# First query product in its own PSUM bank with one wait per operand, and earlier dummy matmuls on a zeroed tile

## The edit

Three things are edited. The first query product is written as a function of its own: it waits for `wqk_hi` and `xT_hi`, then for `xT_lo`, and then for each half of `wqk_lo` directly ahead of its matmul, with the hi*hi matmuls first. It goes to bank `BO0` in place of `BQ`, and so do the reads of it by ScalarE and VectorE. At the start, VectorE clears a tile `blank`, and TensorE runs 19 matmuls on it as soon as that is done, in place of 14 transposes of the identity tile behind GpSimd; the dummies between the turned weights and `wqk` go from 6 to 4. The number of matmuls in the query product is unchanged, and so are their sizes.

```diff
+        blank = sb("blank", [P, P])
...
+        def q_bank(g):
+            return BO0 if g == 0 else BQ
...
+            def warm_up(count):
+
+                for _ in range(count):
+                    pe.matmul(BO0[:, 0:P], blank[:, :], blank[:, :], start=True, stop=True)
...
+            def first_query():
+
+                x_hi, x_lo = x_pair(0)
+                pe.wait_ge(w_hi_set, C)
+                pe.wait_ge(xT_hi_set, 1)
+                for d in range(C):
+                    cols = slice(d * P, (d + 1) * P)
+                    dst = q_bank(0)[:, d * N:(d + 1) * N]
+                    for k in range(C):
+                        pe.matmul(dst, wqk_hi[:, k, cols], x_hi[:, k, :], start=(k == 0), stop=False)
+                    pe.wait_ge(xT_lo_set, 1)
+                    for k in range(C):
+                        pe.matmul(dst, wqk_hi[:, k, cols], x_lo[:, k, :], start=False, stop=False)
+                    for k in range(C):
+                        pe.wait_ge(w_ready, k + 1)
+                        mm = pe.matmul(dst, wqk_lo[:, k, cols], x_hi[:, k, :], start=False, stop=(k == C - 1))
+                mm.then_inc(q_made, 1)
...
+            pe.wait_ge(blank_set, 1)
+            warm_up(19)
             pe.wait_ge(ident_set, 1)
-            keep_busy(14)
             pe.wait_ge(qk_in, 32)
             for e in range(C):
                 turn_weight(wq_s, wq_ps[e], (e,))
                 turn_weight(wk_s, wk_ps[e], (e,))
-            keep_busy(6)
+            keep_busy(4)
             query_weights((BZ0[:, 0:D], BV[:, 0:D]))
             pe.wait_ge(vo_in, 32)
             turn_weight(wv_s, wv_ps, range(C))
             keep_busy(6)
-            pe.wait_ge(w_hi_set, C)
-            query(0, 0)
+            first_query()
...
-                act.activation(flat(qT_hi), q_ps[:, :], ACT.Copy).then_inc(q_hi_set, 1)
+                act.activation(flat(qT_hi), q_bank(c)[:, :], ACT.Copy).then_inc(q_hi_set, 1)
...
-                low(flat(qT_lo), q_ps[:, :], flat(qT_hi)).then_inc(q_lo_set, 1)
+                low(flat(qT_lo), q_bank(c)[:, :], flat(qT_hi)).then_inc(q_lo_set, 1)
...
+            dve.memset(blank[:, :], 0.0).then_inc(blank_set, 1)
```

More of the change, by code:

```diff
@@ L180, in gnn_kernel @@
         p_in = [sem("p_in0"), sem("p_in1")]
-        zeros_set, ident_set, const_set = sem("zeros_set"), sem("ident_set"), sem("const_set")
+        blank_set, zeros_set, ident_set, const_set = sem("blank_set"), sem("zeros_set"), sem("ident_set"), sem("const_set")
         wT_made, wqT_out, wkT_out, wvT_out, w_made, w_hi_set, w_ready = (
```

## The computation

```python
# layer 0
Q = x @ Wq; K = x @ Wk; V = x @ Wv
sc = einsum('bld,bmd->blm', Q, K) * scale
sc = where(adj == 0, -inf, sc)
w = softmax(sc)
x = layer_norm(x + einsum('blm,bmd->bld', w, V) @ Wo + bo, gamma0, beta0)
# layer 1
for j in range(2):
    mask = (adj == j + 1)
    weight = mask / (sum(mask, -1) + 1e-13)
    direct.append(einsum('bnm,bmd->bnd', weight, x))
out = relu(concatenate(direct, -1) @ W + b)
x = layer_norm(out + x, gamma1, beta1)
```

## Where the time went without the edit

| what | value |
|---|---|
| time, median of 3 runs | 368.17 us (367.73 to 368.66) |
| profiled execution: its own time / span of the profile | 369.05 us / 367.1 us |
| granted TensorE clock, mean over the span | 0.99 |
| PE (matmul) busy | 350.7 us, 96% of the span |
| PEld (weight load) busy | 334.2 us, 91% |
| DVE (VectorE) busy | 334.5 us, 91% |
| ACT (ScalarE) busy | 329.4 us, 90% |
| POOL (GpSimd) busy | 309.9 us, 84% |
| share of TensorE in the chain that ended last | 61% |

### Profiler output for the unedited kernel

How to read it: one execution, slowest core, us unless ns; L and a number is a source line. 1 busy time by engine, 2 the same in 40 slices (tenths; PEclk the granted TensorE clock), 3 DMA queues, 4 the chain that set the end, 5 groups by cost and what they waited for, 6 DMA issues and landing times.

```text
span 367.1 us, 10097 instructions
## 1 busy us (share of the span) xinstructions
PE 350.7 (96%) x2638; PEld 334.2 (91%) x2638; DVE 334.5 (91%) x1101; ACT 329.4 (90%) x837; POOL 309.9 (84%) x390
## 2 busy tenths in 40 slices
PE   7899979999999999999999999999999999999991
PEld 7898869999999999999999999999999989999771
DVE  1798867999999999999999999999999999999886
ACT  2579975999999999999999999999999989999972
POOL 0258694889999999999999999999999989998984
PEclk9999989999999999999999999999999999999997
DMA  8749426576667676676667756666676668693202
GB/s 201 215 120 169 115 73 171 147 180 178 176 171 185 171 183 165 185 189 171 172 164 185 186 164 182 180 169 170 176 183 176 172 169 177 182 166 88 58 29 86
DMA packets 134982, 58.74 MB, mean 160 GB/s; under 512 B 101168, under 2 KB 134960, under 8 KB 134960
## 3 DMA queue, kind: packets, MB, share of 16 engines
q1 hardware_dynamic: 133856, 57.44, 62.5%
q10 hardware_dynamic: 1104, 1.05, 0.9%
HBM read 34.60 MB, written 15.47 MB: 136 GB/s over the span
## 4 chain that ended last, share of the span: by engine, by line
PE 61%; ACT 9%; POOL 7%; SPq 6%; DMA 5%; DVE 5%; issue 5%; DVEq 0%; ACTq 0%; POOLq 0%
PE bank L382 14%; PE bank L378 14%; PE bank L379 14%; PE bank L435 10%; PE bank L454 3%; PE bank L455 3%; PE bank L459 3%; DMA prob_blocks<-prob_scratch 3%; SPq L255 2%; ACT y L640 2%; SPq L270 2%; ACT prob L684 2%; ACT square L653 2%; POOL rstd L1251 2%; DMA x_blocks<-in_x_dram 1%
## 5 line engine op out<-in xcount | busy, mean ns | idle before, releaser
L640 ACT ACTIVATE y<-y,affine 128x256 f32<-128x256 f32 x122 | 66.3, 594 | 3.9 <-POOL affine L1257 3.9
L379 PE MATMUL bank<-w_hi,nb_hi 128*128 128x256 f32 x248 | 65.2, 285 | 0.0
L378 PE MATMUL bank<-w_lo,nb_hi 128*128 128x256 f32 x248 | 65.1, 284 | 0.0
L653 ACT ACTIVATE square<-y,ln_sum 128x256 f32<-128x256 f32 x122 | 61.3, 503 | 1.1
L1294 POOL TENSOR_TENSOR x_bo<-x_s,bo_r 128x512 f32<-128x512 f32 x32 | 41.4, 1295 | 14.3 <-DMA bo_r<-in_L_gnn_bo_dram 10.2
L890 DVE TENSOR_SCALAR_CACHE_REDUCE mask_n<-adj_s 128x256 bf16<-128x256 int32 x128 | 51.1, 406 | 0.3
L382 PE MATMUL bank<-w_hi,nb_lo 128*128 128x256 f32 x248 | 50.2, 284 | 0.2 <-DVE nb_lo L876 0.2
L1251 POOL TENSOR_TENSOR rstd<-var_eps,minus_half 128x2 f32<-128x2 f32 x64 | 44.6, 698 | 5.0
L379 PEld LDWEIGHTS bank<-w_hi,nb_hi 128*128 128x128 f32 x248 | 47.5, 192 | 0.0
L378 PEld LDWEIGHTS bank<-w_lo,nb_hi 128*128 128x128 f32 x248 | 47.4, 191 | 0.0
L1270 POOL TENSOR_TENSOR y<-y,gamma_r 128x512 f32<-128x512 f32 x31 | 40.2, 1296 | 6.4 <-ACT y L640 6.3
(11 more groups left out here) (153 smaller groups left out, 1240.8 us busy)
## 6 DMA issues: line engine op xcount, KB each, us to landing
x_blocks<-in_x_dram SPq DMA_DIRECT2D x128, 64.0 KB, 2.4
adj_s<-in_adj_dram SPq DMA_DIRECT2D x32, 256.0 KB, 3.0
x_s<-in_x_dram SPq DMA_DIRECT2D x32, 256.0 KB, 2.9
out_dram<-y SPq DMA_DIRECT2D x31, 256.0 KB, 2.2
prob_scratch<-prob SPq DMA_DIRECT2D x27, 256.0 KB, 2.1
prob_blocks<-prob_scratch SPq DMA_DIRECT2D x108, 64.0 KB, 2.2
mask_t<-mask_n SPq DMA_TRANSPOSE x64, 2.8
w_s<-in_L_gnn_W_dram SPq DMA_DIRECT2D x1, 512.0 KB, 5.7
```

Source lines behind the costliest of these rows:

```text
L378: pe.matmul(dst, a_hi, b_lo, start=(n == 0), stop=False)
L379: pe.matmul(dst, a_hi, b_hi, start=False, stop=False)
L640: act.activation(y, y, ACT.Identity, bias=affine[:, g % 2, layer, 0, t:t + 1], scale=affine[:, g % 2, layer, 1, t:t + 1]).then_inc(norm_se ...
L653: act.activation(square[:, T * layer + t, :], ends(layer, g)[t][:, 0:D] if g >= late(layer) else y[:, t, :], ACT.Square, scale=-float(D), ...
```

## On the chip

Run time stayed within half a per cent, up by 0.31%.

The change made the kernel slower by about 0.3%: 369.23 us (median of 19 executions, 367.38 to 371.52) against 368.36 us (19 executions, 366.36 to 369.27), a ratio of 1.0031 with the 95% interval [1.0017, 1.0046]. The profiled execution after took 369.04 us itself, beside 369.05 us for the one before, so the two spans (367.2 and 367.1 us) do not show the difference. The head of the two traces does.

What follows compares the result with a forecast made beforehand. The prediction took TensorE, busy for 96% of the span, to bound the kernel. From 368.17 us it took 0.6 us off at the head, with the dummies costing nothing, and forecast 367.5 us, between 365.9 and 368.6 us.

Steps and rivals of the forecast that it cites:

- The price of a dummy: At the start on TensorE: 19 dummies at 0.23 us each from about 0.9 us end near 5.3 us.
- So they cost nothing: At the start: dummies end near 5.3 us, first real work waits for the weights' DMA until 5.29 us, cost nothing.
- Five matmuls off the path, 0.6 us: Head, first query product: one wait per operand lets five matmuls of 0.12 us run before the second remainder half, 0.6 us.
- It survives to the end: From the head to the end: the 0.6 us gain should remain, since the loop has almost no idle TensorE.
- The low stretch of the clock: After TensorE's stall at about 48 us: granted clock 0.57 from 52 to 56 us, about 1.7 us; recurrence open.
- The other side: Shifted stalls, at 48 us or in the tail, bring one more low clock stretch, 1.7 us: 369.3 us; slower 0.08.

## Afterwards

### Why the prediction was wrong

The prediction was 367.5 us, between 365.9 and 368.6 us, 0.67 us under the 368.17 us of the kernel before. Measured were 369.23 us, 0.87 us over the 368.36 us that the kernel before took beside it, and a ratio of 1.0031 [1.0017, 1.0046]. The main cause is the dummy work at the start: 19 float32 matmuls that run as 38 instructions and hold TensorE until 7.9 us. The first weight turns start 2.65 us later than before, when they started as their data landed, and 1.2 us of that reach the critical chain. With 9 of them in place of 19 and nothing else changed the ratio was 0.9989 [0.9968, 1.001] (367.79 us).

**The price of a dummy: the step that failed.** The prediction priced a dummy matmul at 0.23 us, the price of a dummy transpose (14 in 3.22 us), and let 19 end at about 5.3 us, just as the first weights land. Each is two instructions: the timeline after has "x38", 7.05 us in all, 0.37 us for each dummy. Nineteen dummies as transposes of the identity tile take 4.29 us, and the kernel then takes 367.95 us, ratio 0.9998 [0.9982, 1.0015]. The profile before held the warning: each product of two weights is written as four float32 matmuls, and its row counts eight, in 1.89 us.

The Trainium skill, page "FP8 and Floating Point Precision", section "TensorE Precision Notes", says that true float32 takes four passes through the array. The trace agrees that such a matmul costs a multiple: a float32 dummy takes two instructions of 0.107 us each at the fast pace, 0.21 us for 128 columns, and a transpose of a float32 tile takes one, 0.11 us. How many passes an instruction makes, no run here shows.

**"So they cost nothing": failed with it.** The prediction let the dummies cost nothing as they would end when the weights land, and it noted that VectorE and ScalarE wait for the first x until 7.95 us. There was slack, but less than 2.65 us, and its size is read on TensorE. Before, the first query product starts 3.91 us behind the product of the turned weights, as it waits for the remainder of `wqk`, which hangs on x; after, 2.74 us behind it, with TensorE busy all the time. So 1.17 us were absorbed, 0.28 us were saved ahead of that, mostly by the two later dummies that are gone, and 1.20 us came through. The late transposing of x (9.13 in place of 7.95 us) was not on the chain.

**Five matmuls off the path, 0.6 us: right in size, but only where TensorE is free.** The prediction had one wait per operand move five matmuls ahead of the last half of the remainder. With the new first query product alone, the product starts at 10.11 in place of 10.79 us, the first score 0.68 us earlier, and the kernel takes 367.08 us, ratio 0.9977 [0.9956, 0.9999]. That the trace agrees so well with 0.6 us is partly luck: x came 0.23 us earlier in that execution, and the limit was not the last half of the remainder but TensorE's own earlier work. In the changed kernel the dummies take nearly all of the gain: putting the old product back there costs 0.11 us in the trace, and the ratios of 1.0033 and 1.0031 cannot be told apart.

**"It survives to the end": right, and so does a loss.** The trace after carries the delay of 1.21 us unchanged to 55 us. The first score of a profile and the time go together over the kernels, with the caution that the score is of one execution each, and that the ratio is to the kernel before as timed beside each:

```
dummies, query product             first score   median      ratio
14 transposes, new                    15.06      367.08      0.9977
9 matmuls, new                        15.29      367.79      0.9989
19 transposes, new                    15.56      367.95      0.9998
14 transposes, old (before)           15.74   367.68-368.36  1
19 matmuls, new (after)               16.95      369.23      1.0031
19 matmuls, old                       17.36      369.13      1.0033
28 matmuls, new                       17.90      370.85      1.0087
```

**The low stretch of the clock: a real size, but no cause.** The prediction left open whether the fall of the granted clock to 0.57 at 52 to 56 us would come again. In the profile after it did not, worth 1.5 us, and it is why the two spans are equal. It speeds up the kernel after in that profile, so it cannot be what made it slower. The seven profiles of the table divide by it: the four with a first score up to 15.74 us have such a stretch between 48 and 56 us, the three from 16.95 us on have none, behind a stall of 2.6 us in all seven. But the executions do not bear out that the late head avoids it. The mean granted clock is 0.9908 over the 19 executions of the kernel after and 0.9907 over 35 of the kernel before, taken beside the later runs. One such stretch, 3.4 us at half the clock, is 3.4 / 2 / 367 = 0.0046 of that mean, and the standard error of the difference is 0.0007. So if the kernel before always had it and the kernel after never, the means would lie well apart.

**The other side.** The prediction gave 0.08 to slower, by one more low stretch of the clock, and named 369.3 us for it. The measured 369.23 us meets that number by luck: the profile after has no such stretch while TensorE works, and the slower result came by the dummies.

What stays open is the share of 0.87 us against 1.21 us: the interval of the ratio runs from 0.6 to 1.7 us, so the difference between the delay in the trace and that of the time is not resolved.

### What to carry to other kernels

Price dummy work by the rows of the same operation and type in the profile and not by source lines (here a float32 matmul was two instructions, a transpose one), and let it end ahead of the moment when the first real operand lands. Read the slack where the chain that gets longer meets the one that ended last so far, here on TensorE ahead of the first query product (about 1 us idle before), and not at a wait of another engine: it covers only its own length, and behind it every microsecond counts. Two profiles with equal spans don't show that two kernels are equal: follow one instruction through both timelines, and see which difference is there from the start and which comes from a single event.

### What the runs showed of the hardware

The moment at which TensorE doubles its pace is not set by the start of its work alone. With the dummies from 1.05 us in each case, the weight loads went from about 6 or 7 to 11 per microsecond at about 6.4 us in the profile of the changed kernel, and at about 4.5 us in that with 28 dummies (each count includes loads that lie only partly in the stretch). The two paces, 0.21 and 0.107 us for one load, are a factor of two apart, as the levels of 1.2 and 2.4 GHz are. The granted clock reads 1.00 all along, so in the first microseconds this column does not show the slow pace; the counts do. Weight loads of TensorE by stretch (the columns are the stretch and its length, busy time with the count, clock, DMA share and GB/s), first the changed kernel:

```profile
3.50:4.50 1.00, 1.00 (x6) 1.00 1.12 362
4.50:5.50 1.00, 1.00 (x7) 1.00 1.17 323
5.50:6.50 1.00, 1.00 (x7) 1.00 1.11 259
6.50:7.50 1.00, 1.00 (x11) 1.00 1.07 261
```

and the one with 28 dummy matmuls:

```profile
3.50:4.50 1.00, 1.00 (x7) 1.00 1.12 363
4.50:5.50 1.00, 1.00 (x11) 1.00 1.16 337
```

The kernel before, whose transposes began later, at 1.53 us, was at the fast pace by 5.3 us (0.44 us for the first pair of turns). With the new query product alone, whose start of TensorE is the same in the source, the first pair still took 0.69 us, from 4.97 us. The Trainium skill, page "TensorE: Matmul & The Clock Gate", section "What you observe", has the transition move by 500 ns to either side from run to run; here it lay some 2 us apart in two profiles with the same start, of which that with 28 dummies is from another chip than the other experiments. It follows that the cost of dummies that overrun varies with the execution: the same matmul costs 0.43 us ahead of the doubling and 0.21 us behind it. Starting the dummies half a microsecond sooner brought no earlier fast pace that these profiles show: with nine from 1.05 us the first weight turns, from 5.23 us, still ran at the slow pace (0.66 us for the first pair).
